# Eight cores, four attention-and-experts layers: one program without barriers, heads on 64-row halves, first keys placed by TensorE

## The chip, the cores and the metric

One Trainium2 chip; the kernel runs on 8 cores, two for each of four sequences. Both cores of a sequence compute the whole sequence (256 tokens of 128 features) through four cross-attentions and three expert layers; only in the last layer's self-attention and experts does each core take its own 128 rows. No core waits for another. The metric is the device time of the slowest core, in microseconds (us): median 371.59 over three runs of the kernel before (371.35 to 371.9).

The engines: TensorE (PE in the profile, its weight loads PEld), VectorE (DVE), ScalarE (ACT), GpSimd (POOL) and SyncE (SP), which here only issues DMAs.

## The reference

`x` is (4, 256, 128), the context (4, 512, 128). Four layers, each `x = x + attention(norm(x))` and then `x = x + experts(norm(x))`:

```python
x = x + L0_xattn(norm(x), ctx, mask0, ...)        # 16 heads of 8 features, 512 keys
x = x + L0_ffn(norm(x), ...)                      # norm again, 8 experts of 512 gelu units, top 2 of a softmax
x = x + L1_xattn(ctx, norm(x), ...)               # staircase mask: key j seen by query i if j // 4 <= i
x = x + L1_ffn(norm(x), ...)                      # 8 experts of 352, gelu(w1 x) * (v1 x), top 2
x = x + L2_xattn(norm(x), ctx, mask_keys, mask2)  # masked keys, masked pairs
x = x + L2_ffn(norm(x), ...)                      # 8 experts of 256, silu(gate x) * (up x), sparse mixer
x = x + L3_xattn(norm(x), ctx, ctx, ...)
x = x + L3_ffn(norm(x), ...)                      # convolution of 3 rows, self-attention, norm, 8 experts of 512 relu units, norm
```

Every attention is softmax(q k^T / sqrt(8)) v for 16 heads, with a projection before and behind it. All experts are computed for all rows and weighed by their gates.

## The kernel before

**Parts.** The program has six parts, each a block of engine programs with a barrier at its end: the first attention; three parts `experts(l)` for l = 0, 1, 2, each with the experts of layer l, the rest of attention l (the second tile of 128 queries) and attention l + 1 as far as it goes; the self-attention of the own rows; the last experts. Semaphores belong to a part and are cleared and given back behind it. Within a part the order of each engine's steps is written by a list scheduler (`Steps`), from a table of costs by step and engine, which always takes the step that can begin first, and among these the one with the longest way to the end; in the self-attention the order comes from hand-set lags (`OWN_LAGS`).

**Heads as operands.** Scores are needed nearly in float32, from bf16 products. Queries and keys are split in three bf16 pieces (high, middle, low), and six blocks of 8 rows hold the pairs of pieces whose products count, 48 rows a head. Two heads form a pair. A pair's queries are one operand QOP of 128 rows: head 0 at rows 0 to 47, head 1 at rows 48 to 95, a row of ones (row 96, against a mask row in the keys) and four rows for the maxima, high and low part of each head's. The keys of each head are an operand of 128 rows by 512 columns of its own, KOPS [128, 2, 8, 2, 512], in which the other head's rows are zero and the shift rows of the head are -1. Queries are put into their rows by TensorE, with matrices of zeros and ones (PLACE_Q, L564) and copied to QOP (L715, L813). Keys are put into theirs by DMA: the three pieces are stored in device memory (`k_parts`, L370) and read back, 6 transfers (L380).

**One attention, one tile of 128 queries.** The scores of a head are one product of 128x512 (L581), whose maximum over the keys VectorE takes (L783; L780 with a mask). GpSimd splits four heads' maxima in two bf16 parts (L437, L439), TensorE turns them into rows (L599, five rows for a pair, at column tile 96) and ScalarE copies these rows into QOP (L719). The transposed scores (L626, eight products of 128x128 for a pair) then come with the maximum subtracted, ScalarE takes the exponentials of a pair (L733), the sums over keys (L649) write each head's 8 features and the denominator as a column tile of 32, and the rest divides (L789, L792), projects (L675) and adds (L800). In the first experts' part the staircase mask of the first tile is added by a small product behind each transposed score.

**First attention.** SP loads context, weights, x and constants, then waits for the key pieces, stores and places them, and only behind these transfers issues the 8 transfers of the first experts' weights (L890) and ten late ones of constants (L891 to L903). SP waits for all of them at its end, ahead of the barrier. Zeros in KOPS are cleared by VectorE and GpSimd (L948, L916, L938).

**Own attention.** Its keys are placed by TensorE already: for each pair 6 products of 256 columns (L1648) and one ScalarE copy (L1597).

Of the kernel before, what the change touches and what calls it, by code (L numbers as in the profile page):

```python
# [30 lines left out]
P = 128  # L31
# [13 lines left out]
PARTS = 6  # L45
CW = PARTS * DH
ONE_ROW = 2 * CW
SHIFT_ROWS = 5
# [6 lines left out]
         "turn_gates": 0.11, "warm": 0.43, "gated_biases": 0.22}  # L55
ACT_US = {"kept": 0.16, "high": 0.25, "placed": 0.57, "shifted": 0.26, "exps": 0.91, "summed": 0.16, "c_kept": 0.25,
# [3 lines left out]
          "inputs": 0.26, "h": 0.20, "weigh": 0.26, "second": 0.22, "gates": 0.40, "masked": 0.60}  # L60
POOL_US = {"root": 0.50, "out_root": 0.50, "parts": 0.40, "exponentials": 1.60, "k_rest": 1.10, "k_low": 1.10, "bias": 0.30, "staircase": 3.00,
           "unseen": 7.00}
DMA_US = {"k_store": 2.00, "k_place": 4.50, "inputs_there": 8.00, "keys_there": 9.00}
# [35 lines left out]
def signals(nc, phase, names):  # L99

    return {n: nc.alloc_semaphore(f"{phase}_{n}") for n in names.split()}

LEFT_NAMES = ("q_made q_hi q_rest q_mid q_lo q_set q_placed turned kept biased scored maxed shift_hi shift x_made x_read "
              "scored_t exps summed o_kept rc var rstd norm_rows").split()


def give_back(nc, live, *phases):


    if live:
        nc.clear_and_free_semaphores(live.pop(0))
    left = [s[n] for s in phases if "scored_t" in s for n in LEFT_NAMES if n in s]
    live[0:1] = [(live[0] if live else []) + [sem for s in phases for sem in s.values() if sem not in left], left]
# [55 lines left out]
class Chain:  # L171
# [5 lines left out]
    def go(self, ins):  # L177
        self.n += 1
        ins.then_inc(self.sem, 1)

    def wait(self, but):

        self.eng.wait_ge(self.sem, self.n - but)
# [6 lines left out]
def build(nc, d, out):  # L190
    ctx = ExitStack()
    with ctx:
# [9 lines left out]
        KOPS = sb("KOPS", [P, 2, NP, 2, SK], BF16)  # L202
# [7 lines left out]
        PLACE_K = sb("PLACE_K", [P, NP, 2, 3, P], BF16)  # L210
        MINUS = sb("MINUS", [P, SK], BF16)
        MROW = sb("MROW", [P, SK], BF16)
# [15 lines left out]
        HL = sb("HL", [P, NT, NP, SHIFT_ROWS], BF16)  # L228
# [5 lines left out]
        M0 = sb("M0", [P, SK], U8)  # L234
# [44 lines left out]
        live = []  # L279
# [29 lines left out]
        def keys_tensor(pe, s, a, src, n, k_bank):  # L309
            pe.matmul(k_bank[:, 0:n], WA[:, a, 1, :], src[:, 0:n], start=True, stop=True).then_inc(s["k_made"], 1)  # L310
# [1496 lines left out]
```

## Time and profile before

| what | us |
|---|---|
| median of three runs | 371.59 |
| the profiled execution | 370.94 |
| its span, core 2, the slowest | 369.1 |
| spans of the other cores | 365.4 to 369.0 |
| first attention, to the last norm | 59.62 |
| the three experts' parts begin at | 59.90, 142.3, 223.2 |
| self-attention begins at, last experts at | 314.8, 346.3 |

Busy on the slowest core: TensorE 303.7 us (82%), VectorE 209.6 (57%), ScalarE 182.1 (49%), GpSimd 72.9 (20%). The share of busy time is an average over stages with different limits; the windows by stretch below say which engine fills which. A row of a timeline is one instruction, or several of one kind in a row (x8), with the time from the start of the first to the end of the last; in brackets is how long its engine stood idle before it and what ended the wait. Products overlap: the start of one to the start of the next is shorter than the duration of one.

### The profile page before, as it was taken

The page shows a single profiled execution, that of the slowest core. Times are in us where ns is not written, and L with a number is a line of the kernel's source. Part 1 is how long each engine was busy: PE and PEld are TensorE (multiplying, and loading weights), DVE is VectorE, ACT ScalarE, POOL GpSimd, SP SyncE. Part 2 cuts the span into 40 slices and gives each one's busy share as a digit, 9 for nine tenths or more (in the row PEclk, how much of TensorE's full clock was granted, in tenths as well). Part 3 has the DMA queues.
Part 4 walks back from the last instruction along what each step waited for, and adds up shares of the span by engine and source line. Part 5 has one row for each costly group of instructions (what it writes and reads, how often), then busy time and mean ns, then how long its engine had stood idle before and what let it go on. Part 6 is the DMA issues. An engine that isn't in the chain of part 4 may idle for free. (4 is left out here: it accounts for less than half of the span.)

```text
span 369.1 us, 8577 instructions; the slowest of 8 cores (365.4 to 369.1 us)
## 1 busy us (share of the span) xinstructions
PE 303.7 (82%) x3278; PEld 233.4 (63%) x3278; DVE 209.6 (57%) x637; ACT 182.1 (49%) x360; POOL 72.9 (20%) x160
## 2 busy tenths in 40 slices
PE   4425975999799987999799987997899887797794
PEld 2321543987479765977398746865687464484594
DVE  7804665446793665574867482763896762252322
ACT  2220553779337744368134725465239273267273
POOL 8700104301153103210110004210311010010200
PEclk9975896899969999999999998999999898599899
DMA  3139910110008600210018100210067000000000
GB/s 94 44 108 304 319 49 10 60 62 4 0 1 264 227 2 16 70 46 2 2 63 230 54 2 29 63 40 2 0 196 263 2 3 0 3 0 2 2 0 9
DMA packets 12082, 24.39 MB, mean 66 GB/s; under 512 B 1817, under 2 KB 7434, under 8 KB 11914
## 3 DMA queue, kind: packets, MB, share of 16 engines
q1 hardware_dynamic: 12042, 23.85, 20.7%
q8 instruction: 27, 0.44, 0.5%
q14 instruction: 13, 0.11, 0.1%
HBM read 22.10 MB, written 1.64 MB: 64 GB/s over the span
## 5 line engine op out<-in xcount | busy, mean ns | idle before, releaser
L733 ACT ACTIVATE PT<-PS 128x1024 f32<-128x1024 f32 (+1 forms) x64 | 61.0, 983 | 18.3 <-PE PS L626 15.6
L581 PE MATMUL PS<-KOPS,QOP 128*128 128x512 bf16 x128 | 49.8, 418 | 20.3 <-issue 9.0
L783 DVE TENSOR_REDUCE NM<-PS 128x1 f32<-128x512 f32 x80 | 52.2, 684 | 22.3 <-PE PS L581 21.4
L1455 PE MATMUL PS<-W,H 128*128 128x128 f32 (+1 forms) x352 | 60.7, 283 | 0.0
L1441 PE MATMUL PS<-XNT,W 128*128 128x128 f32 (+1 forms) x384 | 53.9, 282 | 1.2 <-ACT XNT L1370 0.9
L1455 PEld LDWEIGHTS PS<-W,H 128*128 128x128 f32 (+1 forms) x352 | 51.5, 198 | 1.6 <-issue 0.2
L1441 PEld LDWEIGHTS PS<-XNT,W 128*128 128x128 f32 (+1 forms) x384 | 48.7, 192 | 2.8 <-ACT XNT L1370 1.9
L626 PE MATMUL PS<-QOP,KOPS 128*128 128x128 bf16 (+3 forms) x512 | 42.5, 222 | 2.3 <-ACT QOP L719 1.0
L626 PEld LDWEIGHTS PS<-QOP,KOPS 128*128 128x128 bf16 x512 | 34.9, 101 | 13.3 <-ACT QOP L719 5.4
L1379 ACT ACTIVATE H<-PS,C 128x128 f32<-128x128 f32 x96 | 35.1, 368 | 16.0 <-PE PS L1441 8.3
L581 PEld LDWEIGHTS PS<-KOPS,QOP 128*128 128x128 bf16 x128 | 12.0, 101 | 37.3 <-DVE NM L783 13.3
L649 PE MATMUL PS<-PT,V 128*32 128x128 f32 (+1 forms) x1024 | 33.7, 271 | 2.0 <-ACT OT L715 1.1
L437 POOL CAST HL<-NM 128x4 bf16<-128x4 f32 x36 | 7.1, 197 | 141.1 <-DVE NM L783 85.7
L293 POOL TENSOR_TENSOR RSTD<-VE,MINUS_HALF 128x1 f32<-128x1 f32 x20 | 10.9, 554 | 112.7 <-DVE VE L288 112.4
L1384 ACT ACTIVATE HG<-PS 128x256 f32<-128x256 f32 x40 | 15.4, 384 | 33.3 <-PE PS L1441 27.1
L649 PEld LDWEIGHTS PS<-PT,V 128*32 128x32 f32 x1024 | 25.8, 110 | 6.3 <-ACT PT L733 2.2
L1329 DVE SCALAR_TENSOR_TENSOR X<-PS,GA,X 128x128 f32<-128x128 f32 x48 | 16.7, 349 | 18.3 <-PE PS L1455 16.8
L1441 PE MATMUL PS<-XE,W 128*128 128x128 f32 x128 | 26.8, 305 | 0.3 <-DVE XE L1239 0.3
L1441 PEld LDWEIGHTS PS<-XE,W 128*128 128x128 f32 x128 | 21.6, 217 | 2.3 <-DVE XE L1239 1.9
L780 DVE CUSTOM_DVE_ANT_0 SEEN<-PS,NEG 128x512 f32<-128x512 f32 x32 | 21.1, 687 | 1.9 <-PE PS L581 1.7
L1394 ACT ACT_TABLE_LOAD x12 | 15.4, 1283 | 11.1 <-PEq L1154 6.3
L719 ACT ACTIVATE QOP<-PS 5x256 bf16<-5x256 bf16 x32 | 12.1, 377 | 17.0 <-PE PS L599 16.1
(208 smaller groups left out, 430.4 us busy)
## 6 DMA issues: line engine op xcount, KB each, us to landing
W<-in_we SPq DMA_DIRECT2D x16, 512.0 KB, 8.3
W<-in_we SPq DMA_DIRECT2D x8, 544.0 KB, 5.0
W<-in_we SPq DMA_DIRECT2D x8, 384.0 KB
k_parts<-KPARTS SPq DMA_DIRECT2D x12, 128.0 KB, 1.7
KOPS<-k_parts SPq DMA_DIRECT2D x8, 192.0 KB
KOPS<-k_parts SPq DMA_DIRECT2D x8, 128.0 KB
WA<-in_wattn SPq DMA_DIRECT2D x1, 1024.0 KB
R<-in_rows SPq DMA_DIRECT2D x1, 648.0 KB
```

Source lines behind the costliest of these rows:

```text
L581: pe.matmul(bank(2 + i % 2), QOP[:, i // 2, t * P:(t + 1) * P], KOPS[:, a % 2, i // 2, i % 2, :], start=True, stop=True).then_inc(s["score ...
L626: ins = pe.matmul(o[:, x:x + P - q0], KOPS[:, a % 2, p, m, k * P:(k + 1) * P], QOP[:, p, t * P + q0:(t + 1) * P], start=(a != 2), stop=Tru ...
L649: ins = pe.matmul(bank(6)[32 * j:32 * j + 32, q0:P], V[:, a % 2, k, 9 * h:9 * h + 32], PT[:, (NP * t + h // 2) % 8, y:y + P - q0], start=( ...
L733: act.activation(filled(PT[:, u % 8, :]), filled(PS[u % 2 * 2][:, :]), ACT.Exp, scale=SCALE)\
L780: dve.tensor_tensor_reduce(SEEN[:, c % 2, :], x, NEG2[:, t, :] if a == 2 else NEGC[:, :], 1.0, NEG * 4, ALU.add, ALU.max, m).then_inc(s["m ...
L783: dve.tensor_reduce(m, x, AX.X, ALU.max).then_inc(s["maxed"], 1)
L1329: dve.scalar_tensor_tensor(rows_out[:, t, :], bank(4 + r % 2)[:, 0:P], GA[6][:, t, e:e + 1], rows_out[:, t, :], ALU.mult, ALU.add).then_in ...
L1379: act.activation(H[:, n % 4, 0, :], bank(UPS[n % 3])[:, 0:P], ACT.Relu if final else ACT.Gelu, bias=col(f"b1_{l}", nch * rounds[r][1] + c) ...
L1384: act.activation(HG[:, n % 2, :, :], bank(UPS[n % 3])[:, 0:2 * P].rearrange("p (j n) -> p j n", j=2), ACT.Gelu if l == 1 else ACT.Silu).th ...
L1394: act.activation(TABLE[:, :], MINUS_HALF[:, :], function)
L1441: ins = pe.matmul(bank(UPS[u % 3])[0:z, o:o + P], W[:, e, w:w + z], x, start=True, stop=True)
L1455: pe.matmul(bank(4 + r % 2)[:, 0:P], H[0:z, u % 4, j, :], W[0:z, e, down0 + c * P:down0 + (c + 1) * P], start=(c == 0), stop=(c == nch - 1 ...
```

## The change

**No barriers.** The blocks go: `Engines` puts each part's programs straight behind one another on their engine, and one barrier stands at the very end. Semaphores are no longer cleared: `Signal` keeps a running count, `plus(n)` for an increment and `at(n)` for a value that counts from the start of the part. Where a barrier had ordered things, waits are added: for the norm's rows ahead of the transposes, for each expert's weights on TensorE (`weights[e]`) in place of SP's wait for all, for the late constants by each engine at the start of `experts(0)`.

**Heads on 64-row halves.** KOPS becomes [128, 2, 8, 512]: head m of a pair lies at rows 64m to 64m + 50 (the one row, two shift rows, 48 key rows), in queries and keys alike. Scores and transposed scores use only these rows of TensorE's array; the two heads of a pair take turns and write different PSUM banks:

```diff
-                for m in range(2):
-                    o = PS[u % 2 * 2][:, m * 512:(m + 1) * 512]
...
-                    for k, (x, q0) in enumerate(places):
-                        ins = pe.matmul(o[:, x:x + P - q0], KOPS[:, a % 2, p, m, k * P:(k + 1) * P],
-                                        QOP[:, p, t * P + q0:(t + 1) * P], start=(a != 2), stop=True,
...
+                for k, (x, q0) in enumerate(places):
+                    for m, o in enumerate(heads):
+                        rows = head_rows(m)
+                        ins = pe.matmul(o[:, x:x + P - q0], KOPS[rows, a % 2, p, k * P:(k + 1) * P],
+                                        QOP[rows, p, t * P + q0:(t + 1) * P], start=(a != 2 and k == 0), stop=True,
```

With the staircase, its eight small products come behind the eight scores of the pair. The maxima's rows are turned by four transposes for two pairs (three rows each, at column tiles 0 and 64), and copied half by ScalarE and half by VectorE, a new step `shifted_v`:

```diff
+            def shift(t, g):
+                dve.wait_ge(*s["x_made"].at(turn["shift", t, g] + 1))
+                rows = head_rows(1, SPECIAL)
+                dve.tensor_copy(QOP[rows, GROUP // 2 * g:GROUP // 2 * (g + 1), t * P:(t + 1) * P],
+                                bank(7).bitcast(BF16)[rows, 0:GROUP // 2 * P]
+                                .rearrange("p (j n) -> p j n", j=GROUP // 2)).then_inc(*s["x_read"].plus(1))
```

**First keys by TensorE.** In the first attention the key pieces are no longer stored and read back. For each pair TensorE puts them into their rows and ScalarE copies the result, adding the constant rows as a bias; the memsets of KOPS go:

```diff
+                    o = bank(K_BANKS[p % len(K_BANKS)])
+                    pe.matmul(o, PICK[:, :], MROW[:, :], start=True, stop=False, skip_group_check=True)
+                    for part in range(3):
+                        ins = pe.matmul(o, PLACE_K[:, p, part, :], KPARTS[:, part, :], start=False, stop=(part == 2),
+                                        skip_group_check=True)
+                    ins.then_inc(*s["k_set"].plus(1))
...
+                    act.activation(KOPS[:, a % 2, p, :], bank(K_BANKS[p % len(K_BANKS)]), ACT.Identity,
+                                   bias=EXTRA[:, 1:2]).then_inc(*s["k_copied"].plus(1))
```

The norms, keys and placings of this part are now steps of the scheduler. SP issues its loads without waiting: context, x, the weight pieces, constants, the eight expert weights, the late ones; two pieces of the attention's weights are issued by ScalarE. TensorE begins with six products of 512 columns whose result nobody reads. The later attentions still place their keys by DMA.

**Own attention.** Placing takes two pairs at once, with 3 products of 256 columns for a pair in place of 6 and a copy of 128x512 for two pairs; its 8 maxima of 2 x 256 become 16 of 256; scores and shifts go as above.

## Rows read from the trace of the kernel before

**Rows 1.** Windows of core 2 by stretch; the header names the columns.

```profile
core 2: us, PE busy (x) PEld busy (x) DVE busy (x) ACT busy (x) POOL busy (x), PEclk, DMA share, GB/s
0.00:31.40 31.40, 10.66 (x64) 8.02 (x64) 14.52 (x26) 7.05 (x13) 15.06 (x36) 0.87 0.38 103
...
59.90:314.80 254.90, 229.50 (x2625) 179.96 (x2625) 158.29 (x516) 137.21 (x266) 49.73 (x99) 0.95 0.19 62
```

**Rows 2.** Windows of core 2, the last of the first stretch; same columns.

```profile
22.50:31.40 8.90, 0.00 (x0) 0.00 (x0) 0.00 (x0) 1.18 (x2) 0.00 (x0) 0.56 0.74 188
```

**Rows 3.** Timeline, first attention: start, us, engine, line, operation, count, idle before.

```profile
7.00 0.69 ACT L329 ACTIVATE KPARTS<-PS,C 128x512 bf16<-128x512 f32 x1 [4.79 <-PE PS L310]
...
10.50 0.66 PE L545 MATMUL PS<-IDF,XN 128*128 128x128 f32 x2 [1.89 <-DVE XN L297]
...
13.01 3.63 DVE L767 CAST QPARTS<-QREST 128x128 bf16<-128x128 f32 x1
...
13.29 10.10 SPq L380 DMA_DIRECT2D KOPS<-k_parts  x6
...
17.26 0.23 DVE L767 CAST QPARTS<-QREST 128x128 bf16<-128x128 f32 x1
...
20.30 1.27 ACT L715 ACTIVATE QOP<-PS,IDF 128x512 bf16<-128x512 f32 x2 [1.85 <-PE PS L564]
...
31.43 1.01 PE L581 MATMUL PS<-KOPS,QOP 128*128 128x512 bf16 x2 [8.96 <-issue]
...
38.95 6.54 SPq L902 DMA_DIRECT2D KOPS<-MINUS  x2
...
45.42 0.19 POOL L437 CAST HL<-NM 128x4 bf16<-128x4 f32 x1 [2.35 <-DVE NM L783]
```

**Rows 4.** Timeline around the ends of the parts; same columns.

```profile
59.27 0.35 DVE L297 TENSOR_SCALAR XN<-XN,MV,RSTD 128x128 f32<-128x128 f32 x1 [0.66 <-POOL RSTD L293]
59.90 1.28 ACT L1394 ACT_TABLE_LOAD   x1 [4.68 <-PEq L866]
...
61.30 0.26 ACT L1370 ACTIVATE XNT<-PS 128x128 f32<-128x128 f32 x1
...
142.32 1.28 ACT L1394 ACT_TABLE_LOAD   x1 [3.24 <-PEq L1154]
...
223.30 1.10 PE L310 MATMUL PS<-CTX,WA 128*128 128x512 f32 x2 [1.59 <-PEq L1154]
...
227.26 1.06 PE L1441 MATMUL PS<-XNT,W 128*128 128x128 f32 x4
...
316.69 0.80 PE L1623 MATMUL PS<-XPAD,WCONV 128*128 128x256 f32 x1 [1.14 <-POOL XPAD L1527]
...
346.34 0.30 PE L1419 MATMUL PS<-IDF,ROWS 128*128 128x128 f32 x1 [1.61 <-PEq L1523]
```

**Rows 5.** Timeline of TensorE inside the first experts' part.

```profile
84.08 0.60 PE L581 MATMUL PS<-KOPS,QOP 128*128 128x512 bf16 x2
...
85.47 0.38 PE L581 MATMUL PS<-KOPS,QOP 128*128 128x512 bf16 x1
85.78 0.28 PE L599 MATMUL PS<-IDB,HL 128*5 128x128 bf16 x2
...
86.22 0.61 PE L626 MATMUL PS<-QOP,KOPS 128*128 128x128 bf16 x8
86.76 1.08 PE L649 MATMUL PS<-PT,V 128*32 128x128 f32 x32
```

**Rows 6.** Groups by line and shape, VectorE, 31.4 to 59.9: busy us, mean ns.

```profile
L783 DVE TENSOR_REDUCE NM<-PS 128x1 f32<-128x512 f32 x24 | 15.5, 686 | 19.0 <-PE PS L581 18.6
```

**Rows 7.** Groups by line and shape, whole span.

```profile
L626 PE MATMUL PS<-QOP,KOPS 128*128 128x128 bf16 x464 | 41.0, 226 | 2.3 <-ACT QOP L719 1.0 <-ACT PT L733 0.6
...
L813 DVE COPY XNT<-PS 128x128 f32<-128x128 f32 x6 | 1.8, 292 | 9.7 <-PE PS L545 9.7
```

**Rows 8.** Timeline of the own attention.

```profile
327.99 0.82 PE L1648 MATMUL PS<-KPARTS,PLACE_K 128*128 128x256 bf16 x6
```

More of the change, by code:

```diff
@@ L517, in turns, with shifts_to @@
                     turn[a][tuple(step)] = len(turn[a])
+        def shifts_to(turn, step):
+            return sum(x[0] == "shift" and turn[x] < turn[step] for x in turn)
         def key_tiles(a, t):
@@ L1009, in build @@
+                own = {"keys": keys, "values": values, "k_set": k_set}
+                do = attention_tensor(pe, a, s, s, None, turn[a])
+                for whose, what, *where in order["pe"]:
+                    if whose == "f":
+                        own[what](*where)
+                    else:
+                        do(what, *where)
+            return s, turn[a], [s[f"w{e}"] for e in range(NE)], s["late"]
         UPS = (0, 1, 6)
@@ L1492, in self_attention @@
+            return (s, turn[prep], [f[f"w{e}"] for e in range(NE)], None) if prep else None
+        def self_attention(before):
             a, nk, n = 4, SQ, OWN
@@ L1502, in put_row @@
                 return time
-            for p in range(NP):
-                put_row(OWN_LAGS["pair"] * p, p, "place", "placed")
-                shifted = put_row(OWN_LAGS["pair"] * p, p, "scores", "maxima")
-                if p % 2:
-                    u = p // 2
-                    end = put_row(shifted, u, "parts", "shift", "shifted", "scores_t", "exps", "sums", "summed", "rows",
-                                  "divide")
+            for u in range(NG):
+                put_row(2 * OWN_LAGS["pair"] * u, u, "place", "placed")
+                for p in (2 * u, 2 * u + 1):
+                    shifted = put_row(OWN_LAGS["pair"] * p, p, "scores", "maxima")
+                end = put_row(shifted, u, "parts", "shift", "shifted", "scores_t", "exps", "sums", "summed", "rows",
+                              "divide")
             put_row(end, 0, "cols", "c_kept", "out")
@@ L1706, in rows @@
-                    def rows(u):
-                        my_turn("rows", u)
-                        pe.wait_ge(s["o_kept"], u + 1)
-                        pe.transpose(XB[:, 0:P], OT[:, u % 2, 0:n], IDF[:, :]).then_inc(s["x_made"], 1)
-                    parts = {"place": place_pair, "scores": scores, "shift": turn_shift, "scores_t": scores_t,
-                             "sums": sums, "rows": rows}
-                    for what, i in steps:
-                        if what in parts:
-                            parts[what](i)
@@ new lines, in rows @@
+                def rows(u):
+                    my_turn("rows", u)
+                    pe.wait_ge(*s["o_kept"].at(u + 1))
+                    pe.transpose(XB[:, 0:P], OT[:, u % 2, 0:n], IDF[:, :]).then_inc(*s["x_made"].plus(1))
+                parts = {"place": place_pairs, "scores": scores, "shift": turn_shift, "scores_t": scores_t,
+                         "sums": sums, "rows": rows}
+                for what, i in steps:
+                    if what in parts:
+                        parts[what](i)
@@ L1724, in build @@
+                my_turn("cols", 0)
+                pe.transpose(XB[:, 0:P], ON[:, 0, :], IDF[:, :]).then_inc(*s["x_made"].plus(1))
+                my_turn("out", 0)
+                pe.matmul(XB[:, 0:P], CT[:, 0:n], WA[:, a, 3, :], start=True, stop=True).then_inc(*s["x_made"].plus(1))
+                for _ in range(2 * WARM[2 * 4]):
+                    pe.matmul(bank(0), IDB[:, :], SPECIALS[:, :], start=True, stop=True)
+            return s, None, weights, None
         before = first_attention()
```

1631 lines of the change are left out of this document (870 added, 761 removed).

## The prediction

> **What bounds the kernel now.** First the table of windows by part [rows 1]: it shows whether TensorE fills a stretch. From 59.90 to 314.80, where the experts and the attentions around them are interleaved, TensorE is busy 229.50 of 254.90 us at a granted clock of 0.95, and the next engine, VectorE, 158.29: TensorE's order and its speed set the time there, and an edit counts by what it does to TensorE's list. The first 31.40 us are another matter: TensorE 10.66, VectorE 14.52, and [rows 2] the last 8.90 us of them without one product while the DMA engines are 0.74 busy. The timeline of the first attention [rows 3] names the wait: the six transfers that put the keys into KOPS are issued from 13.29 on, the queries are placed at 21.57 (20.30 + 1.27) and only at 31.43 does the first score product start, with 8.96 idle before it. The rows at the ends of parts [rows 4] show the barriers; those on the tail of TensorE's timeline [rows 5] show what a product costs and what a change of the array's shape costs.
>
> **1. First keys placed by TensorE.** Removed: a store of three key pieces and six placing transfers ahead of the scores [rows 3]. Added, per pair of heads, a one-row product, three products of 512 columns and one ScalarE copy of 128x512. A score product of 512 columns takes 0.22 us behind another at full clock (two in 0.60, one in 0.38 [rows 5]), so 4 x 0.22 = 0.88 per pair; a 128x512 copy from PSUM takes ScalarE 0.69 (two in 1.27) [rows 3]. The new path: TensorE's keys product moves from an end near 7.0 to some 7.7 (six warm products now stand before it); high, rest, middle and low pieces are four passes over 128x512 at the 0.69 of the high one [rows 3] and three hand-overs of about 0.1, to 10.8; first pair 0.88 + 0.69, to 12.4. That is earlier than the queries. Their path, from the transpose at 10.50 to the copy ending 21.57, is 11.1 us, with 3.4 lost in one cast that took 3.63, while its twin at 17.26 takes 0.23; beside it POOL was clearing KOPS, and that clear goes, both tiles no longer wait for one another, and the transpose comes about 1.3 earlier (fewer clears on VectorE and POOL ahead of it). 9.2 + 11.1 - 3.4 leaves 16.9, less about 1.3 for tile 1's products, copies and cuts that stood between tile 0's two groups: 15.6. So the first scores start at 15.6 instead of 31.43, **-15.8**. From then to the last maxima's split at 45.42 were 14.0 us; sixteen reductions at the 0.686 of their group [rows 6] fill 11.0 of it at most, and the rest is a slow start, with a granted clock of 0.56 in the idle stretch before it, mostly the lower level of 1.2 GHz [rows 2]; now TensorE places keys and queries up to the first score; I take 13, **-1**. Eight pairs of placing now share TensorE and ScalarE with queries and scores: at worst 8 x 0.88 + 8 x 0.69 = 12.6 us would push the scores back by half of it, at best nothing; bounds of the step -20 and -10. Sum **-16.8**; this part would end near 42.8.
>
> What hid behind the keys is now exposed sooner: 8 expert weight transfers and the constants. Before, they were issued from 23.4 (13.29 + 10.10, when the placing transfers are out) to 45.49 (38.95 + 6.54) [rows 3], 22 us; now the queue has no stores to wait for and starts on them at about 3.5, so they end near 26, under the 42.8. If they came late, TensorE would wait for each expert's weights and all engines for the constants; I put that inside the range. ScalarE now issues two of the first weight transfers itself, ahead of its first pass at 7.00 [rows 3], under the wait for the keys product.
>
> **2. No barriers.** First boundary: XN ends 59.62 (59.27 + 0.35); behind a table load of 1.28 that the barrier holds back to 59.90 comes the copy of its transpose at 61.30, which could start near 60.15 [rows 4]: -1.15. At 142.32 the same load: -1.3 with the gap of the barrier. At 223.30 the barrier also holds the keys product, whose inputs lie there long before; it and the values stand ahead of the expert's first product at 227.26, 4.0 later; done early, they leave a transpose, a copy and the hand-overs, about 1.2 in all: -2.8. In the next, the convolution waits 1.14 at 316.69 for a border that POOL clears only behind the barrier: -0.9. The last, before 346.34 with 1.61 of idle, about -0.45. Sum **-6.6** (bounds -9 and -3: without barriers the orders are unchanged, and each engine may find another engine's work in the way).
>
> **3. Heads on 64-row halves, in the long stretch.** Three effects on TensorE. (a) Changes of shape. Two scores follow at 0.22 (0.60 - 0.38); from a score at 85.47 to the column-tiled shift at 85.78 are 0.31, and from the end of the queue time of the eight 128x128 products (one is 0.226 [rows 7], eight 0.61, so 0.055 apart: 86.22 + 0.45 = 86.67) to the column-tiled sums at 86.76 is 0.09 more [rows 5]: 0.09 per change, 0.094 as the mean of several such places. There are 36 turns of shift and 36 of sums, column-tiled both, in and out of the full shape 124 times by a count along TensorE's timeline (some stand side by side); with scores and transposed scores a shape of their own, in the same order, I count about 315, some 190 more: 190 x 0.094 = +17.9. (b) Two halves at once. The rows of the sums show four 32-column tiles side by side: 32 products in 1.08 [rows 5], 0.027 each where one alone takes its 128 columns at 0.056. If row halves do likewise, 56 groups of eight transposed scores (464 full-size [rows 7], the rest staircase) lose 4 x 0.056 = 0.22 each, -12.5, and some 20 pairs of adjacent scores 0.2 each, -4. Net +1.4 over all parts, +1 in this stretch. (c) The shift rows are copied half by a new VectorE step, 32 of them, 3 rows of 256 columns each: 0.29 is the copy of 128x128 [rows 7], with 0.23 (the cast) and 0.69 (512 columns, both [rows 3]) as ends; I take 0.35, nearer the first. Some 11 us of VectorE, which is 62% busy here; TensorE waits only where maxima set its pace, +2. Sum **+3**; with (b) the ends are -5 (waits for maxima swallow a third of the changes) and +8 (most of the new copies delay a maximum), without (b) +14 to +17.
>
> Rows show 0.09 for a change of column shape; none shows a row-tiled product. The Trainium skill, *TensorEngine Tiling (Array Packing)*, Tiling Modes, says that changing the tiling mode, unlike changing the tile, drains TensorE: this speaks against the change, and the trace agrees in kind, at 0.09 us. By the four-row-tile speed-up of 3.07 in *TensorE: Matmul & The Clock Gate*, Part 3 of the Trainium skill, two halves would by estimate be 1.54 times as fast and not 2, and the sum by estimate 4 us worse; no row here shows it.
>
> **4. Own attention.** Its pairs go through TensorE; of the six placing products of a pair (0.82 [rows 8]) three go, for eight pairs 24 x at most 0.14 = 3.3, and half of ScalarE's copies with them; VectorE's maxima become 16 of 256 columns, each about half of the 0.686: no change. **-2** (0 to -4).
>
> **The sum.** -16.8 - 6.6 + 3 - 2 = -22.4. The profiled execution took 370.94 us (span 369.1 and 1.8 around it); that is 0.65 under the median 371.59. 370.94 - 22.4 = 348.5, and with the 0.65 about **349 us**.
>
> **Rivals.** *The halves don't overlap* (-16.5 of (b) is lost, partly back because the scores wait for maxima anyway: about 14): 363. For it: no row of this trace has a row-tiled product. Against it: the sums' tiles run side by side. *The first attention gives half*: placing, copies and queries queue on TensorE and ScalarE behind each other, or weights are late; -8.5 instead of -16.8: about 357. For it: ScalarE gets eight more copies of 0.69 between the query copies; against it: the queue is empty there now (7.05 busy of 31.40 [rows 1]). *Dearer changes of shape*, the one on the other side: each passage into or out of the halves costs more than the 0.094 of the rows. The sum turns positive when the 190 extra changes cost 22.4 / 190 = 0.12 more, 0.21 each (0.13 if the halves don't overlap either); at 0.24 with overlap, or 0.15 without, the time is about 375. For it: nothing measured, since no such passage exists here; against it: both directions of the column change agree at 0.09. *More than that*: part boundaries and the maxima-bound stretches, where TensorE waits and a change of shape hides, give 8 more: 340. And the halves might not be what is executed, with heads as slow as before and the changes of shape for nothing: that is the first rival.
>
> **How the numbers follow.** Likeliest, 0.58: 349, own range 343 to 355. No overlap 0.13 at 363, half the first attention 0.13 at 357, dearer changes 0.06 at 375, more 0.10 at 340. Leaving out the dear changes and the far tails of the second and the fourth, 338 to 362 holds 8 in 10. A difference of under 0.2% (0.74 us) can't be told from none here. Faster by more: all but the dear changes and a little, 0.94; within it 0.01; slower 0.05.
>
> **What would show it.** Right: no transfer from k_parts into KOPS in the first part, first score near 15.6, this part ending near 43; each next part's transpose and copy within 0.6 us behind the norm; a group of eight transposed scores in 0.39 instead of 0.62; gaps of 0.09 between shapes; TensorE's busy time in the long stretch unchanged within some us; 36 new VectorE copies of about 0.35; own attention 2 shorter. Wrong: groups of eight still at 0.6, gaps of 0.2 or more, a first score after 22, TensorE idle at the head of the first experts' part with a DMA as releaser, or reductions standing behind the new copies with TensorE waiting for them.

## The result: slower, where a gain was forecast

The changed kernel took 380.52 us in the median of four runs (376.17 to 389.96), the one before 371.47 (370.44 to 371.90). The ratio is 1.0177, with a 95% interval of 1.0090 to 1.0264: slower by some 1.8%, where 349 was forecast. In some executions, most of those on two of the three chips used below (A and C, where before takes 394.04, and 385.84 and 389.00), the clock of a die is held down whatever the kernel, so intervals come from like executions alone, and on A and C the spans of cores not held down are given.

**The page of after** (its slowest core, core 5), busy tenths and granted clock in 40 slices, and two of its groups:

```profile
span 374.4 us, 8731 instructions; the slowest of 8 cores (367.9 to 374.4 us)
...
PE   6999589988999889988999888987969997788795
...
PEclk9998769986697869999999989999987755588899
...
L645 PE MATMUL PS<-KOPS,QOP 51*128 51x512 bf16 x128 | 45.6, 416 | 9.7 <-DVE NM L856 5.1
...
L694 PE MATMUL PS<-QOP,KOPS 51*128 51x128 bf16 (+3 forms) x512 | 27.3, 237 | 1.4 <-DVE QOP L862 0.6
```

The page of before (core 2) has this row for the clock:

```profile
PEclk9975896899969999999999998999999898599899
```

The first thing to see is in the last third of the two clock rows: the slices 31 to 35 read 7, 7, 5, 5, 5 after, and 9, 8, 9, 8, 5 before, while TensorE is well filled in them after (9, 9, 9, 7, 7 in the row of PE). Second, 51 rows in the forms of L645 and L694: the heads are where the change says.

**Where the time went.** The same ten stretches on core 4 of both, cut at the first score product, at the head of the first experts' part (the transpose of its tile 0), then at the transposes of tile 1 and tile 0 by turns, at the convolution and at the last experts; the stretches that the text uses are shown. Columns are those of [rows 1]. Before:

```profile
0.00:33.70 33.70, 10.44 (x64) 7.88 (x65) 14.51 (x26) 7.04 (x13) 15.05 (x36) 0.85 0.44 114
33.70:61.60 27.90, 20.22 (x231) 10.96 (x232) 18.92 (x41) 10.75 (x18) 2.67 (x10) 0.81 0.59 166
...
103.90:143.00 39.10, 36.46 (x453) 29.20 (x452) 26.66 (x82) 21.93 (x53) 9.96 (x12) 0.91 0.36 117
143.00:183.00 40.00, 36.54 (x414) 29.55 (x414) 24.68 (x78) 21.95 (x40) 7.83 (x17) 1.00 0.10 31
...
264.30:316.70 52.40, 43.60 (x575) 32.77 (x574) 35.51 (x109) 26.72 (x46) 8.58 (x24) 1.00 0.27 82
316.70:346.10 29.40, 23.82 (x222) 16.91 (x222) 11.31 (x31) 14.46 (x28) 2.60 (x11) 0.88 0.00 1
```

After:

```profile
0.00:19.10 19.10, 14.62 (x69) 7.14 (x70) 8.41 (x27) 8.64 (x15) 9.18 (x33) 1.00 0.79 235
19.10:48.20 29.10, 21.65 (x272) 11.65 (x272) 20.05 (x45) 15.48 (x25) 3.30 (x13) 0.85 0.37 95
...
91.10:133.50 42.40, 38.59 (x461) 29.09 (x462) 26.38 (x86) 22.88 (x55) 10.31 (x14) 0.86 0.34 107
133.50:171.90 38.40, 35.45 (x416) 28.04 (x417) 24.88 (x78) 19.15 (x37) 7.30 (x14) 0.98 0.10 32
...
254.20:315.70 61.50, 52.21 (x590) 35.33 (x590) 38.38 (x116) 25.75 (x46) 8.57 (x24) 0.78 0.21 70
315.70:346.70 31.00, 25.73 (x205) 14.99 (x207) 13.21 (x43) 12.21 (x25) 3.00 (x11) 0.72 0.01 1
```

After reaches the experts 13.4 us earlier (48.2 against 61.6), and everything from there to the convolution takes 267.5 us where it took 255.1; TensorE is busy in 238.78 of them, and was in 229.27. The stretch just ahead of the convolution alone gives back 9.1 (61.5 against 52.4); its clock is 0.78 where it was 1.00. Where both have a good clock, from the head of the second experts' part, after is the shorter: 38.4 at 0.98 against 40.0 at 1.00. Some of that is the table load that no longer stands at its head; no loss is left in it for the changes of shape.

The clock in that stretch, in steps of 4 us, TensorE alone (busy, instructions, granted clock, DMA share, GB/s). Before, from its quietest part on, and after:

```profile
292.00:296.00 4.00, 3.02 (x12) 1.00 0.00 0
...
304.00:308.00 4.00, 3.03 (x79) 1.00 0.02 4
308.00:312.00 4.00, 2.04 (x35) 1.00 0.00 0
```

```profile
272.00:276.00 4.00, 1.89 (x23) 0.88 1.01 356
276.00:280.00 4.00, 3.54 (x54) 0.50 0.15 50
...
288.00:292.00 4.00, 3.15 (x39) 1.00 0.02 4
292.00:296.00 4.00, 3.77 (x50) 0.51 0.00 0
296.00:300.00 4.00, 3.87 (x55) 0.50 0.03 6
```

Of the two levels, 2.4 GHz (1.00) and 1.2 GHz (0.50), before keeps the upper one through windows of 3.02, 3.03 and 2.04 us of products. After falls to the lower one twice: first behind a window of 1.89, where a lack of work could be the reason, then behind one of 3.15, where busy time doesn't tell it from before. What TensorE ran does. In after's window from 288 these are mainly scores and transposed scores on 51 rows; in before's windows it is scores (from 292), and sums over keys, transposed scores and transposes (from 304), all on 128 rows.

**What arrived as forecast.** Core 4 of after, TensorE and the first engines behind the boundaries:

```profile
18.36 0.82 PE L1131 MATMUL PS<-KPARTS,PLACE_K 128*128 128x512 bf16 x3
19.11 0.39 PE L645 MATMUL PS<-KOPS,QOP 51*128 51x512 bf16 x2
...
48.21 0.45 PE L1564 MATMUL PS<-IDF,XN 128*128 128x128 f32 x1 [4.20 <-DVE XN L335]
...
214.83 1.91 PE L349 MATMUL PS<-CTX,WA 128*128 128x512 f32 x2
215.32 0.34 DVE L335 TENSOR_SCALAR XN<-X,MV,RSTD 128x128 f32<-128x128 f32 x1 [0.66 <-POOL RSTD L331]
...
216.53 0.42 PE L1564 MATMUL PS<-IDF,XN 128*128 128x128 f32 x1
...
232.92 0.40 PE L694 MATMUL PS<-QOP,KOPS 51*128 51x128 bf16 x8
```

No store or placing transfer of keys is left in the first part; eight transposed scores take 0.40 instead of the 0.61 of [rows 5], two scores 0.39 instead of 0.60. From 18.36 three products at 0.22 end their queue time at 19.02, and the first score comes at 19.11: a change into the halves costs 0.09, as a column change does. Counted along core 4 there are 285 changes between all rows, halves and column tiles instead of 124, where about 315 were forecast.

### The profile page after: what moved, and what is told of

The parts are those of the page before. It is cut to its first block, busy times and chain, and to the rows that moved or that the text cites. A ratio compares the mean times of both kernels' runs of the same rounds, so it can differ in the third digit from the quotient of the medians.

```text
span 374.4 us, 8731 instructions; the slowest of 8 cores (367.9 to 374.4 us)
## 1 busy us (share of the span) xinstructions
PE 324.2 (87%) x3364; PEld 227.8 (61%) x3364; DVE 216.7 (58%) x682; ACT 181.3 (48%) x364; POOL 66.1 (18%) x156
## 4 chain that ended last, share of the span: by engine, by line
PE 65%; DVE 15%; issue 11%; ACT 6%; POOL 2%; POOLq 0%; DVEq 0%; ACTq 0%
PE PS L1588 14%; PE PS L1602 9%; PE PS L719 9%; PE PS L645 6%; DVE NM L856 4%; PE PS L694 4%; PE PS L627 3%; ACT PT L806 3%; DVE SEEN L853 2%; PE PS L349 2%; PE PS L735 2%; PE PS L1131 2%; PE PS L688 1%; PE PS L353 1%; PE PS L747 1%
## 5 line engine op out<-in xcount | busy, mean ns | idle before, releaser
L1602 PE MATMUL PS<-W,H 128*128 128x128 f32 (+1 forms) x352 | 63.2, 290 | 0.0
L645 PE MATMUL PS<-KOPS,QOP 51*128 51x512 bf16 x128 | 45.6, 416 | 9.7 <-DVE NM L856 5.1
L1588 PEld LDWEIGHTS PS<-XNT,W 128*128 128x128 f32 (+1 forms) x384 | 47.9, 190 | 3.7 <-issue 2.3
L719 PE MATMUL PS<-PT,V 128*32 128x128 f32 (+1 forms) x1024 | 40.9, 310 | 3.0 <-ACT OT L787 2.7
L719 PEld LDWEIGHTS PS<-PT,V 128*32 128x32 f32 x1024 | 31.3, 127 | 8.6 <-issue 4.7
L645 PEld LDWEIGHTS PS<-KOPS,QOP 51*128 51x128 bf16 x128 | 10.5, 94 | 31.3 <-DVE NM L856 13.6
L694 PE MATMUL PS<-QOP,KOPS 51*128 51x128 bf16 (+3 forms) x512 | 27.3, 237 | 1.4 <-DVE QOP L862 0.6
L694 PEld LDWEIGHTS PS<-QOP,KOPS 51*128 51x128 bf16 x512 | 18.0, 104 | 14.7 <-issue 10.9
L1484 DVE TENSOR_TENSOR H<-PS,HG 128x256 f32<-128x256 f32 x40 | 16.5, 419 | 4.7 <-ACT HG L1526 3.7
L787 ACT ACTIVATE OT<-PS 128x128 f32<-128x128 f32 x32 | 8.7, 272 | 19.2 <-PE PS L719 14.0
```

The source lines that it names most:

```text
L645: pe.matmul(bank(2 + i % 2), QOP[rows, i // 2, t * P:(t + 1) * P], KOPS[rows, a % 2, i // 2, :], start=True, stop=True).then_inc(*s["score ...
L694: ins = pe.matmul(o[:, x:x + P - q0], KOPS[rows, a % 2, p, k * P:(k + 1) * P], QOP[rows, p, t * P + q0:(t + 1) * P], start=(a != 2 and k = ...
L719: ins = pe.matmul(bank(6)[32 * j:32 * j + 32, q0:P], V[:, a % 2, k, 9 * h:9 * h + 32], PT[:, (NP * t + h // 2) % 8, y:y + P - q0], start=( ...
L1484: dve.tensor_tensor(H[:, n % 4, :, :], bank(UPS[n % 3])[:, 2 * P:4 * P].rearrange("p (j n) -> p j n", j=2), HG[:, n % 2, :, :], ALU.mult). ...
L1588: ins = pe.matmul(bank(UPS[u % 3])[0:z, o:o + P], W[:, e, w:w + z], x, start=True, stop=True)
L1602: pe.matmul(bank(4 + r % 2)[:, 0:P], H[0:z, u % 4, j, :], W[0:z, e, down0 + c * P:down0 + (c + 1) * P], start=(c == 0), stop=(c == nch - 1 ...
```

## The experiments

**Theories.** *T1*: products on half of the array's rows bring the granted clock down; all else in the sum was about right. *T2*: TensorE simply has less to do where it waits for maxima, since halves take half as long, and the clock falls with the busy time. *T3*: the clock falls because of the new start or the missing barriers. *T4*: changes into and out of the halves cost more than 0.09 somewhere (rival 3 of the forecast).

### Both kernels again, on chip B

The unchanged files.

> The kernel before once more, for a trace from the same chip as the three below. All theories: 371 us and a mean clock of about 0.92 where nothing disturbs the cores; if the chip holds the clock down whatever runs on it, some dies at 0.83 and 385 to 395.

> The changed kernel once more on the same chip. 376 to 381 if the chip is like the first one; the stretch from the transpose of the last experts' second tile to the convolution at a clock of 0.74 to 0.85, against 0.91 to 1.00 before, on every core.

Before: 374.03 against 374.26 in the same comparison, ratio 1.0007 (0.9964 to 1.0049). After: 380.01 (377.31 to 386.30), clocks 0.863 to 0.893 by core. The loss (380.01 beside 374.26) and the low clock are the kernel's own on another chip too.

### All rows for scores and transposed scores

KOPS gets back one operand per head, whose other half is zero; all else, no barriers and keys by TensorE too, stays:

```diff
-        KOPS = sb("KOPS", [P, 2, NP, SK], BF16)
+        KOPS = sb("KOPS", [P, 2, NP, 2, SK], BF16)
...
-                pe.matmul(bank(2 + i % 2), QOP[rows, i // 2, t * P:(t + 1) * P], KOPS[rows, a % 2, i // 2, :],
+                pe.matmul(bank(2 + i % 2), QOP[:, i // 2, t * P:(t + 1) * P], KOPS[:, a % 2, i // 2, i % 2, :],
...
-                        ins = pe.matmul(o[:, x:x + P - q0], KOPS[rows, a % 2, p, k * P:(k + 1) * P],
-                                        QOP[rows, p, t * P + q0:(t + 1) * P], start=(a != 2 and k == 0), stop=True,
+                        ins = pe.matmul(o[:, x:x + P - q0], KOPS[:, a % 2, p, m, k * P:(k + 1) * P],
+                                        QOP[:, p, t * P + q0:(t + 1) * P], start=(a != 2 and k == 0), stop=True,
```

GpSimd clears KOPS, and each placed pair takes two copies, one for each half. Run on chip A first, then on B:

> The changed kernel, with scores and transposed scores taken over all 128 rows again: each head's keys have 128 rows of their own with zeros in the other head's half, two ScalarE copies per placed pair instead of one; order of steps, barriers and everything else as in the changed kernel. Theory 1 (products on half the rows make the granted clock fall): mean clock back at 0.92 or more, the stretch from the transpose of the last experts' second tile to the convolution back from about 60 to 53 us, the whole about 353 (371.5 less 13 for the first attention and 5 at the ends of parts). Theory 2 (the clock falls because TensorE has less to do when halves run side by side): the same here. Theory 3 (missing barriers or the placing of the first keys make it fall): clock stays near 0.88 and the time near 370 or above. Theory 4 (changes of shape cost more than 0.09 us): clock may stay, time falls by what the changes cost, with stretches at full clock shorter too.

> Scores and transposed scores over all 128 rows, with everything else of the change. Theory 1 (half rows make the clock fall): clock 0.91 or more on cores that nothing disturbs, time about 353 to 358, that last stretch about 54. Theory 3 (missing barriers or the placing of the first keys bring the clock down, as every core of the slower chip showed 0.83 to 0.88): clock about 0.87 again, 370 to 380, the fall in the experts' stretches and not in the last one.

On A 391.31 beside 394.04 of before, with clocks of 0.825 to 0.872: every core held down, so that run decides nothing. On B **369.30** (367.95 to 369.80), ratio to before 0.9876 (0.9792 to 0.9960):

```profile
die 0 (median of its cores): 363.3 us, clock 0.933
die 1 (median of its cores): 361.6 us, clock 0.943
```

against 0.874 and 0.883 for after on the same chip. Undoing this one part of the change turns the loss into a small gain, and the clock is back with no barrier and no old start: T3 falls. The time stays above the 353 to 358 that T1 had named. This kernel has 122 changes of shape, so T4 isn't told apart yet.

### Both heads on the same half

Both heads of a pair use rows 0 to 50, so no two halves can stand side by side. This kernel leaves out the scores of head 1: those of head 0 stand in for them, and its output is not the reference's. The number and the order of the instructions stay.

```diff
-                rows = head_rows(i % 2)
+                rows = head_rows(0)
...
-                        rows = head_rows(m)
+                        rows = head_rows(0)
```

> The changed kernel, but both heads of a pair use rows 0 to 50 for their products, so head 0's scores stand in for head 1's and no two halves can run side by side; the number, length and order of instructions are those of the changed kernel. Theory 1 (half rows lower the clock): clock as low as with the change (0.87 to 0.89) or lower, time 380 to 395, as each group of eight takes 0.61 instead of 0.40. Theory 2 (too little work lowers it): TensorE is busier than with the change, so the clock is back at 0.92 or more, and the time is about 371.5 - 18 + 18 for changes of shape, 368 to 374.

On A 436.92 (417.85 to 438.11), on cores whose clock is 0.758 to 0.864; what of that is the chip's can't be said. The rows do show what the halves are worth. Core 4, in a stretch at a clock of 1.00:

```profile
228.71 0.62 PE L694 MATMUL PS<-QOP,KOPS 51*128 51x128 bf16 x8
...
233.17 0.60 PE L645 MATMUL PS<-KOPS,QOP 51*128 51x512 bf16 x2
```

0.62 for eight and 0.60 for two, as with whole rows. Products on fewer rows are no faster by themselves: the whole gain of 0.40 and 0.39 is two halves side by side. And TensorE, busier by that time, got no clock for it: its best core reads 0.864, where all rows on the same chip reach 0.879. On a chip that holds cores down this is no more than a hint against T2.

### Scores alone, transposed scores alone

Of the edit above the one product or the other.

> As the kernel with all rows, but the transposed scores on 64-row halves again, which run side by side; only the scores take 128 rows. If half-row scores alone bring the clock down (they stand alone while TensorE waits for maxima): clock as with all rows, time equal to all rows or up to 4 lower (56 groups at 0.22 less, against some 130 changes of shape at 0.09). If the transposed scores do: clock between the change and all rows, time 8 or more above all rows.

> The complement of the kernel with full scores: score products on 64-row halves, transposed scores over all 128 rows; keys laid out with zeros as there. If half-row scores, alone on TensorE while it waits for maxima, bring the clock down: clock near the change's (0.87 to 0.89), the stretch to the convolution at 60 us, the whole 376 to 384. If it needs the transposed scores on halves too: clock 0.92 as with all rows and 369 plus some 100 changes of shape at 0.09, up to 378.

Scores on all rows, transposed scores on halves, on B: **366.30** (365.05 to 367.01), ratio 0.9778 (0.9673 to 0.9883). The other way round, on C: 399.40 in all; its cores not held down have spans of 375.4 to 377.7 at 0.900 to 0.905. So, medians of die or of the cores not held down:

| scores | transposed scores | span, us | clock | changes of shape |
|---|---|---|---|---|
| halves | halves (after, B) | 372.8 and 369.5 | 0.874, 0.883 | 285 |
| all rows | halves | 362.5 and 363.9 | 0.922, 0.916 | 201 |
| halves | all rows | 376.4 | 0.904 | 266 |
| all rows | all rows | 363.3 and 361.6 | 0.933, 0.943 | 122 |

Both cost clock, and over the whole span the 512-column scores more than the short transposed ones (0.904 against 0.916 and 0.922), across two chips. In the stretch ahead of the convolution either one back on all rows is enough: there the clock is 0.87 to 0.94 with full scores and 0.90 to 0.93 with full transposed scores, where after has 0.74 to 0.85. Leaving the transposed scores on halves takes 3.0 off the slowest core (366.30 against 369.30). The medians of the dies hardly differ, as two things work against each other: cores of like clock (0.940 to 0.944) span 356.1 to 358.8 with them on halves and 360.0 to 363.4 with all rows, but the clock is lower with the halves.

### More work for the array, or the same work twice

T1 and T2 part here: each kernel adds 128 products of 512 columns, one ahead of each score product. One adds them on all 128 rows, with a result that the score overwrites, the other issues the half-row score twice:

```diff
+                pe.matmul(bank(2 + i % 2), IDB[:, :], SPECIALS[:, :], start=True, stop=True)
                 pe.matmul(bank(2 + i % 2), QOP[rows, i // 2, t * P:(t + 1) * P], KOPS[rows, a % 2, i // 2, :],
```

```diff
+                for _ in range(2):
+                    ins = pe.matmul(bank(2 + i % 2), QOP[rows, i // 2, t * P:(t + 1) * P], KOPS[rows, a % 2, i // 2, :],
+                                    start=True, stop=True)
```

> The changed kernel with every score product of the four cross-attentions issued twice on the same half rows, the second over the first: 128 more products of 0.22 us, much of it where TensorE waits for maxima. Theory 1 (half rows): clock no higher than with the change, time 385 to 400. Theory 2 (too little work): clock higher in the stretches that wait for maxima (0.95 from the last experts' second tile to the convolution instead of 0.74 to 0.85), that stretch 55 us instead of 60, and the whole within 5 us of the change.

> The changed kernel with a full-array product of 512 columns, whose result the score product overwrites, ahead of every score product of the four cross-attentions. If the array's work holds the clock: mean clock 0.93 or more, the stretch to the convolution at 0.95 or above and 56 us or less, although 128 products and as many changes of shape are added. If the half-row form itself brings the clock down: clock no higher than with the change, time 395 or more.

> The changed kernel with each score product issued twice on its half rows, on the same chip as the full-array filling. If the array's work counts and half rows count for less: clock clearly under that of the full-array filling (0.90 or less). If busy time alone counts: the same clock as there.

The doubled scores took 413.15 on A and 406.85 on C, there 1.0388 of before (1.0281 to 1.0496). The filler took 411.75 on C. The die that was not held down, first the filler's, with core 2's stretch ahead of the convolution:

```profile
core 0: 389.4 us, clock 0.929
core 1: 384.6 us, clock 0.946
core 2: 385.4 us, clock 0.946
core 3: 379.8 us, clock 0.959
...
272.45:335.06 62.61, 54.50 (x620) 34.10 (x619) 38.83 (x116) 25.66 (x46) 8.62 (x24) 0.95 0.18 68
```

and those of the doubled scores:

```profile
core 0: 383.3 us, clock 0.901
core 1: 386.0 us, clock 0.889
core 2: 386.6 us, clock 0.884
core 3: 384.8 us, clock 0.897
...
270.66:333.12 62.46, 54.30 (x619) 34.02 (x619) 38.65 (x116) 25.69 (x46) 8.62 (x24) 0.84 0.20 69
```

Same columns, same places, about the same span, and in the stretch shown the same busy time: with all rows the clock is 0.929 to 0.959, with half of them 0.884 to 0.901, where after alone has 0.863 to 0.893 on B. T2 falls as the whole cause: TensorE busier on half rows gets little of its clock back. Some it does get, ahead of the convolution (0.84 to 0.89, where after has 0.74 to 0.85 and T2 named 0.95), so a share of T2 in that stretch isn't ruled out. T4 falls too: the filler has 417 changes of shape, the most of all, and the best clock. What the filler was to give back in time it didn't: that stretch takes 62.3 to 62.6 at 0.91 to 0.95, where 56 or less at 0.95 had been named, as the 128 added products take up what the clock returns. And every half-row product here is a product of the 64-row form too; whether the number of rows counts or the form by itself, no run separates. Of TensorE's clock gate the Trainium skill, *TensorE: Matmul & The Clock Gate*, Part 1, says that it follows how busy TensorE has been. Where busy means time in products, these two runs don't agree with it, and the measurement decides: what ran in the array counts as well.

### Which engine copies the shift rows

The second copy goes from VectorE to ScalarE, in one kernel on the halves, in the other with scores on all rows. The scheduler then writes the orders of all engines anew, so each run shows the move and its new order together:

```diff
-                add((a, "shifted_v", t, g), (a, "shift", t, g))
+                add((a, "shifted_v", t, g), (a, "shift", t, g), (a, "shifted", t, g), us=0.26, engine="act")
...
+            def shift_2(t, g):
+                act.wait_ge(*s["x_made"].at(turn["shift", t, g] + 1))
```

> The changed kernel with both halves of the shift rows copied by ScalarE; VectorE's new copy is gone from the four cross-attentions. If these copies, standing behind two reductions of 0.6 us, hold up the transposed scores: 3 to 8 us under the change (372 to 377). If the clock alone sets the time there: within 1 us of the change.

> Full scores, halves for the transposed scores, and both shift copies on ScalarE. If the VectorE copies cost time with the clock near 0.92 too: 3 to 8 us under the kernel with full scores, 358 to 363. If not: 366.

On halves 393.72 on C, its cores not held down 373.0 to 375.5 at 0.87: no gain over after. With scores on all rows 378.05 beside 385.84; its die that was not held down has spans of 352.7 to 357.3, 355.1 in the median, against 362.5 on B with the copy on VectorE: **about 7 us**. Most of that goes with the clock, which is 0.942 to 0.956 there against 0.922: cores of like clock span 358.8 and 356.4 to 357.4 (0.942), 354.4 and 352.2 (0.959 and 0.960), some 2 us apart. Three of its stretches on core 2: the two ahead of and behind the head of the second experts' part, and the one ahead of the convolution.

```profile
96.30:135.20 38.90, 34.15 (x457) 27.53 (x456) 22.56 (x75) 24.44 (x59) 9.91 (x12) 0.96 0.36 117
135.20:172.80 37.60, 34.28 (x417) 27.78 (x417) 23.26 (x75) 20.79 (x41) 7.38 (x15) 1.00 0.10 33
...
250.30:301.80 51.50, 43.05 (x591) 29.67 (x591) 35.30 (x108) 28.73 (x54) 8.63 (x24) 0.97 0.24 84
```

38.9, 37.6 and 51.5, where before has 39.1, 40.0 and 52.4 and after 42.4, 38.4 and 61.5. One way in which the copy on VectorE can cost time stands in after's first part: both copies wait for the same transposes, but VectorE's stands behind two maxima in its order, and ends 0.99 behind ScalarE's (26.48 against 25.49):

```profile
24.86 1.29 DVE L856 TENSOR_REDUCE NM<-PS 128x1 f32<-128x512 f32 x2 [0.38 <-PE PS L645]
...
25.13 0.36 ACT L792 ACTIVATE QOP<-PS 3x256 bf16<-3x256 bf16 x1
...
26.19 0.29 DVE L862 COPY QOP<-PS 3x256 bf16<-3x256 bf16 x1
...
26.53 0.63 PE L694 MATMUL PS<-QOP,KOPS 51*128 51x128 bf16 x16
```

TensorE's transposed scores start 0.05 behind it. How much of the 7 us this makes isn't shown. The page of after puts only 0.6 us of TensorE's idle time ahead of transposed scores down to this copy (its row of L694, above), so direct waits are little of it, and why the clock is higher with the copy on ScalarE stays open.

### The best of these together

In one stretch, from the head of the first experts' part to its tile 1, with tile 1 of the first attention in it, the copy is better left on VectorE (41.2 us with it there, 44.0 on ScalarE); everywhere else it goes to ScalarE. Once with transposed scores on halves, once on all rows:

```diff
+                add((a, "shifted_v", t, g), (a, "shift", t, g), None if (a, t) == (0, 1) else (a, "shifted", t, g), us=0.26,
+                    engine="dve" if (a, t) == (0, 1) else "act")
```

> Full scores, halves for the transposed scores, and the shift copies of VectorE moved to ScalarE except for the second tile of the first attention, beside the gelu of the first experts, where ScalarE's two copies made that stretch 44 instead of 41 us. If that is the only place where they hurt: 2 to 3 us under the kernel with all copies on ScalarE, about 0.96 of the kernel before on undisturbed cores (351 to 354 of span). If the order shifts elsewhere: equal to it.

> All rows for scores and transposed scores, the shift copies as in the run before this. If the VectorE copy costs what it cost with full scores (7 us of span): 356 where all rows took 363. Halves for the transposed scores would then be worth 2 to 5 us by themselves.

With halves for the transposed scores **374.57** (373.74 to 378.31) beside 389.00 of before on the same chip: ratio **0.9600** (0.9532 to 0.9668), the lowest ratio of the kernels here. Its four cores that were not held down span 353.6 to 358.8, where 351 to 354 had been named; with all copies on ScalarE such cores have 350.6 to 360.5, so the 2.8 of that one stretch can't be seen in them. All rows: 377.89 (377.37 to 378.30), 0.971 of the same 389.00; its two cores not held down in the profiled execution have spans of 356.0 and 352.9, the 356 that had been named. The same move thus takes some 6 off all rows too (363.3 and 361.6 on B), 4 to 5 of it at like clocks (359.6 to 361.1 at 0.946 to 0.950 against 355.3 to 356.7 at 0.951 and 0.952).

### Barriers back

`all_engine_barrier()` between the parts, with all rows for the scores:

> As the kernel with all rows, with a barrier of all engines put back between the six parts. It sizes the step on barriers: by the prediction's sum 4 to 7 us slower than without them (the expected 6.6, of which about 2 need keys that come early), if barriers cost nothing, equal within 0.5.

> All rows, with barriers of all engines put back between the six parts, to be set against 0.988 of the kernel before, which all rows reached without them. By the prediction's sum 4 to 7 us slower, 373 to 376 where the kernel before takes 374; if the work behind a barrier waits for the norm anyway, within 1.5 us.

On A 387.16, ratio to before 0.9845 (0.9600 to 1.0091), beside 391.31 without them, both with a clock held down: nothing can be read from that pair. On C 385.31; its cores 2 to 5 have spans of 363.2 to 369.3, about 366, against 363 without barriers on B. The barriers are worth about 3 us by that, across two chips, so a rough size, and not the 6.6 of the forecast.

## Why the prediction was wrong

**The step that failed is step 3**, and most of all in one thing: it took TensorE's clock in the long stretch, the 0.95 of [rows 1], as given, while it changed what TensorE runs there. After has 0.90 there on core 4, and TensorE's busy time in it, which was to stay unchanged within some us, grew by 9.5. Its terms (a) and (b) were right in kind and nearly in size. Changes: 285 - 124 = 161 and not 190, 0.09 each. Overlap: 0.40 for eight, where 0.39 stood in the list of signs. At a good clock the stretch from 133.50 to 171.90 is 1.6 shorter than in the kernel before. The clock's share can be read inside after itself, whose cores do the same work at different clocks: the stretch ahead of the convolution takes 59.0 us at 0.85 (core 1), 61.5 at 0.78 (core 4) and 62.7 at 0.74 (core 5). For cores 1 and 5, and for core 5 the stretch that begins at 91.10 on core 4:

```profile
257.00:316.00 59.00, 49.18 (x591) 33.00 (x591) 38.34 (x116) 25.48 (x46) 8.58 (x24) 0.85 0.22 73
...
258.20:320.90 62.70, 53.94 (x591) 35.97 (x591) 38.33 (x116) 25.77 (x46) 8.58 (x24) 0.74 0.21 68
...
91.15:137.57 46.42, 43.09 (x461) 32.75 (x460) 26.76 (x86) 23.09 (x55) 10.33 (x14) 0.76 0.32 98
```

The line through the three, drawn on to 1.00, gives 54, so by estimate some 7.5 of the 9.1 lost there are clock. For the stretch from 91.10, 42.4 at 0.86 (core 4) and 46.4 at 0.76 (core 5) put 2.0 of its 3.3 on the clock. Together 9.5, an estimate. That the half rows cause it is shown by the pair of filler and doubled scores, and by the table of four; the lines through cores only size it. Measured by undoing it, scores on all rows take some 13 off the slowest core (366.30 against 380.01 on B).

**No rival had it.** The third, on the other side, forecast 375 for dearer changes of shape; that it lies nearest to the 380.52 is luck, as its mechanism is wrong: the stretch at a clock of 0.98 and the filler's 417 changes show it. The chances (0.05 for slower) followed from that list of mechanisms.

**Step 3, the new VectorE copy.** Forecast 32 at 0.35 and +2; they take 0.29 (9.3 us in all). In the changed kernel itself, moving them off VectorE gained nothing (373.0 to 375.5). With scores on all rows it gained about 7, some 2 of it at like clocks. So the +2 isn't shown to be wrong by itself; what the sum lacked is again the clock, and why it rises with the move stays open.

**Step 1, the first keys.** The first score comes at 19.1 and not at 15.6, and the part takes 13.4 less to the first experts, where steps 1 and 2 together said 18. The forecast had the queries' transpose at 9.2; it comes at 9.12. From 11.35 on TensorE then runs without a gap: six pairs of keys at some 1.07 each and two groups of queries stand ahead of the first score in its order. The bound for that was named ("push the scores back by half of it") and left out of the value. No weight transfer holds TensorE up at the head of the first experts' part: its 4.20 of idle there ends with the norm.

**Step 2, the barriers.** The table load no longer waits (at the first two boundaries it is done before the norm), and the transposes follow the norm within 0.15 and 0.05 at the first two boundaries (48.21 behind 48.06, 133.49 behind 133.44). At the third the -2.8 supposed that the keys product is done early. It runs at 214.83 for 1.91, in TensorE's order just ahead of the transpose, which starts at 216.53, 0.87 behind its norm. Worth about 3 in all, by the rough size above.

**Step 4, the own attention.** 31.0 against 29.4, where 2 less was forecast, at a clock of 0.72 against 0.88. At like clocks the forecast saving is there in part: near 0.8, before takes 30.9 at 0.79 and after 30.7 at 0.80 (core 5) and 29.2 at 0.82 (core 2); at 0.95, before takes 29.1 on cores of B and all rows 28.1 on cores of C. So at like clocks 0.2 to 1.7 are saved, and the low clock turns that into a loss. Whether the half rows bring the clock down here too, no run separates: the filler, which puts no full products there, has 0.74 to 0.82.

**The sum, for core 4.** Forecast 369.0 - 22.4 = 346.6, measured 367.9, 21.3 more: first attention with its boundary 4.6, the long stretch 14.4, the own attention 4.0, the last experts -1.7. Of the 14.4, 9.5 are clock by the estimate above; the other 4.9, with the third boundary among them, no run takes apart. Part of it lies from 171.90 to 254.20, where the clock is not the reason: 82.3 at 0.98, where before takes 81.3 at 0.94, and 80.2 at 0.98 on its core 0. The metric adds that the slowest core counts: core 5 at a clock of 0.872 spans 374.4, and other executions had a core at 0.854 and 377.8.

The prediction weighed two rules of the Trainium skill. *TensorEngine Tiling (Array Packing)*, Tiling Modes: a change of mode drains TensorE; the trace agrees that a change costs time, 0.09 us, the same for row tiles as for column tiles. *TensorE: Matmul & The Clock Gate*, Part 3: by its 3.07 for four row tiles two halves were put, as an estimate, at 1.54; here eight products in 0.40 against 0.62, a single one being 0.226, leave 0.17 against 0.39 for the seven that follow, twice as fast or more, and the measurement decides.

## What to carry to other kernels

A change that makes products smaller in the array is to be costed with the granted clock as a term of its own: read the clock of the stretch before, ask which products keep it up there, and try one kernel that does the same with zeros on the other rows. Row halves paid, at like clocks, where two short products of a pair could stand side by side (the transposed scores), and cost clock where long products were what filled the array (the scores). Compare kernels at like clocks before giving a gain to the step that was moved: of the 7 us that came with moving one small copy to another engine, some 2 were left at the same clock.

## What the runs showed of the hardware that was not expected

- With products on 51 of 128 rows the granted clock fell to 0.50 behind a stretch of 4 us in which TensorE was busy for 3.15; the same products with zeros on the other rows keep it over the whole span (0.933 and 0.943 by die against 0.874 and 0.883). Zeros in the operand did no harm to it.
- More work can mean a better clock: 128 products on all rows whose result nobody reads raised it from 0.863 to 0.893 (after, B) to 0.929 to 0.959 (C). The time didn't follow: these cores span 379.8 to 389.4, where after has 369.1 to 375.5.
- Two row halves overlap fully, and one half alone is no faster than the whole array (0.60 for two of 512 columns, 0.39 with both halves).
